# First-batch keys split into bf16 parts on VectorE, with a new merge order

### Which function is being tuned?

```python
# layer 1: two causal softmaxes over halves of the normalised, rotated heads
q = _apply_rotary(_rms_norm(q), cos, sin) * q_gain
k = _apply_rotary(_rms_norm(k), cos, sin)
a1 = _causal_attn(q1, k1, v1, scale, mask)
a2 = _causal_attn(q2, k2, v2, scale, mask)
y = jnp.concatenate([a1 - lp * a2, a1 + lp * a2], axis=-1)
...
# layer 2: 16 heads of 8, no mask
scores = jnp.einsum('bhqd,bhkd->bhqk', Q, K) / np.sqrt(Hd)
out = jnp.einsum('bhqk,bhkd->bhqd', jax.nn.softmax(scores, axis=-1), V)
```

### What was edited?

For batch 0, and there alone, the keys of layers 1 and 2 are split by VectorE, right behind the step that produces them, with its own semaphore `keys_done`; GpSimd splits the queries of that batch as before and skips the keys. SyncE waits for `keys_done` before it stores the key parts. The string MERGE is a new one: the same steps of the same streams, interleaved otherwise from its first line on.

```diff
+        def by_vector(b, n):
+            return b == 0 and n == 1
...
+        keys_done = signals("split_vector", 1)
...
+            def split(src, part, t):
+                dv.tensor_copy(part[:, 0, :], src).then_inc(*vstep.up())
+                dv.wait_ge(*vstep.now())
+                dv.tensor_tensor(t, src, part[:, 0, :], ALU.subtract).then_inc(*vstep.up())
+                dv.wait_ge(*vstep.now())
+                dv.tensor_copy(part[:, 1, :], t).then_inc(*vstep.up())
+                dv.wait_ge(*vstep.now())
+                dv.tensor_tensor(t, t, part[:, 1, :], ALU.subtract).then_inc(*vstep.up())
+                dv.wait_ge(*vstep.now())
+                return dv.tensor_copy(part[:, 2, :], t)
...
@@ VectorE, nrm1
+                if by_vector(b, n):
+                    for w in kpart.free(1, b) + tF.free("hq", 1, b, n):
+                        dv.wait_ge(*w)
+                    dv.wait_ge(*nrm_mul.at(b, n))
+                    split(u, kpart(1, b), tF("hq", 1, b, n)).then_inc(*keys_done.up(1, b))
+                    tF.give(("hq", 1, b, n), keys_done.now())
+                    tU.give((b, n), keys_done.now())
...
@@ VectorE, qk2
+                if by_vector(b, n):
+                    for w in kpart.free(2, b) + tF.free("hq", 2, b, n):
+                        dv.wait_ge(*w)
+                    dv.wait_ge(*qk2_b.at(b, n))
+                    split(t, kpart(2, b), tF("hq", 2, b, n)).then_inc(*keys_done.up(2, b))
+                    tF.give(("qk2", b, n), keys_done.now())
+                    tF.give(("hq", 2, b, n), keys_done.now())
...
@@ GpSimd, nrm1 and qk2
+                if by_vector(b, n):
+                    return
...
@@ SyncE, stack
-                sy.wait_ge(*part_done.at(lay, b, 1))
+                sy.wait_ge(*(keys_done.at(lay, b) if by_vector(b, 1) else part_done.at(lay, b, 1)))
```

More of the change, by code:

```diff
@@ L27 @@
 MERGE = (
[L28 to L51, removed]
+    "11al2al2c2l2clcl2c2l3c2lc2l2cl3cl2cl4cl2cl5clc2lc2lb3cb3j4cj2bcbcbjc2j2cjcj2c3j2cjcjc2jbcb6cb4c3jcjc"
@@ new lines @@
+    "jcj2cb2cb2cj2cj4clcb2cl3jl3cjb2ljl3j2lbl2j2l2j2l2b3jl7j3lj5lcj3cjb7c2bl2jcjcjc2j7c2b3cb3j7c2jbjb3j3c"
+    "2jc2j6cbjb3j2cjcjb3j7cj2blj2c3jc2jb2cjcj4c2b2l2j2cjc4j7c4lj2l2j2ljclclcj2l3cl2clj2c5lbcl2bj2cjbjcj2l"
+    "c2jcj4cb2j3cbjl2jlj2lbjbl2j2l3jblb4jc2bjl2jajljljb2jab4jlbajlbljl5jl5jljljcj2bj2djd2ja2dabjbdb2jb3jb"
+    "djdb4ja3jbjb4jcjeb2jbajb2jc2eb2e3jea3jbejecjbje2jeje2jc4j2ejae2j3ejcea3ea2ea2e2c2ececd4c7ed6ed4ec7ec"
+    "33ecec2ece3d4c2bcdbdc2bcb2c2bk2bdk2bc2bk4bkc2bd2bck2bk2bk2bd2b2ekc2bcbebebceke2bdbek2bk2bekbc2bcbece"
@@ new lines @@
+    "c2bkebkbed2bkebebcb2ebk2bc2bk2bkbd2beke2bekb2e2bk2bde2bekbebece2be2c2beke2bkece2cbebebkb2ec2b2edkbec"
+    "bebebke2beke2bebebkebebcecbebke2bekb2ek2ebce2becbkebcbebeckecbebebecebeb2e2bekecbek2ebeb2ecb2ebke2be"
+    "ceceke2b2ek2ekec2edk2cdece3cekededk2bebc2bce2bcbk2b2e2bkbk2bebebkbcbce2cbebke2bke2bec2bekbc2b2cbk2bc"
+    "b2ebck2bcebckbkb2c2bc2bk2bdbekc2beke2becbe2ce2b2cbkbeck2becebeb2ceckebk2bcbcbebkebcbeb4cbecebkbke2be"
+    "kb2e2bcebebck2bcbkb2cbdck2bkbebecebebcbcb2ekbeb2cebkbcbekebcecbec2bcecebkbc2ebkebeke2bcbece3cecbe2ce"
@@ new lines @@
+    "2becbkeke2bekcebedcb2e2cece3c2ekec2b2ebebebececbe3cbebeke2cbe2bekbekecekcek2c2e2ck2ekc2b2e2bebebkbcb"
+    "cbebk2bcbebebkc2bebkebebke2bcebcbe2ck2ce2bk2bc2be2cbkbe2bcekcbcbckbebkc2b2ebcbecbk2bcb2c2bc2kbcbebce"
+    "bke2bkecbcb2ebcdcbcbek2cbcec2bekbebe2b2ekbebk2e2bke2bebebeke2be2bebebkebeke2b2ebeb2ek2beb2k2bc2b2e2b"
+    "k2b2ebkb2eb2eb2e2bebk2eke2bek6bcbekebebebk4bckbeakbk4bcabebecbkakekckcdcadkbdba2bk4bk2bk2bd2bkbad4bk"
+    "bebekbebebk2b2ebkbebe2bke2bebkebebdbeba2b2e2kbebebkebe2bebk2b2ek2bedbebkb2e2bk2b2ebkbebe2bke2bebebeb"
@@ new lines @@
+    "kb2ebkbebekbebebkebe2bebk2b2e2bekbebekbdebebkbebebkbebebke2be2beke2beaebek2beabeke2bk2b2ebebd2bkbebk"
+    "e2beke2bece2bkbebkbebe2be2bekekbekbdbkebdbebk2bekekbebek2e2bde2bekebebcbebeke2b2e2beke2beke2bekebeba"
+    "b2ekb2ebe2b2e2beke2b2ebkebebkb2e2bekde2bede2bekb2e2bekebebab2e2bkebkbebec2b2eke2beaebebkek2e2bkebebk"
+    "bcbekbebk2bd2ebkb2e2bedbebeke2beke2bedebkebebkbebebebkbebe2b2ebkebek2e2bcebke2bke2b2e2bekebebe2b2e2b"
+    "ek2b2eke2bekb2ebke2b2e2bekeb2ebcebebd2beak2ekek2ekcebebk2be2bekbe2b2ebke2b2e2b2e2bek2e2bk2e2bkebebke"
@@ L54 @@
+    "2b2e2b2e2bekebebaebebk2ekebebebe2beke2bekbebebeke2b2e2b2e2beke2bekebebebkebebabkebc2bak2ba2bkbckac2k"
+    "2bgb2ckbfbk2bc2b2gbcbkbfbgbk2bf2bkbabkfbfbcbk2bgba2bk2bgbk2bfbk2bfkbk2bgbf2bfbck2bgbf2bk2bk2bfa2bfkb"
+    "kbg2bk2bgbg2bkbgckhfk2hgkfhk2chacfhahgaf2cichcgicichicg2hi2cicih2ci2chi2ch2cihihci5ci2ci2ci3cic")
 class Semaphore:
```

### What does the profiler show before the change?

The page is one execution under the profiler, slowest core; times in us unless marked ns, Lnnn a source line. Parts: engine busy times, 40 slices in busy tenths (PEclk is TensorE's granted clock), DMA queues, the critical chain, the costliest instruction groups (busy, mean ns, idle before and its releaser), DMA issues.

```text
span 1366.2 us, 23571 instructions
## 1 busy us (share of the span) xinstructions
PE 1228.6 (90%) x9142; PEld 719.5 (53%) x9142; DVE 898.5 (66%) x1855; ACT 693.8 (51%) x1678; POOL 306.5 (22%) x309
## 2 busy tenths in 40 slices
PE   7967878989998877799999989998899998899998
PEld 4534556767566553565667666744344332234565
DVE  4688644545677778467855667586388886584476
ACT  2553447857655410265346534553565665476621
POOL 1232450000235217411101102076022222001000
PEclk9988989999998986799999999999999999899999
DMA  7100213432004012242533452321330302001000
GB/s 232 49 1 1 66 59 108 125 93 63 22 19 80 23 37 79 76 106 62 114 89 103 129 136 92 107 66 44 50 65 12 70 15 51 11 0 31 1 8 24
DMA packets 65243, 86.11 MB, mean 63 GB/s; under 512 B 9838, under 2 KB 49518, under 8 KB 63470
## 3 DMA queue, kind: packets, MB, share of 16 engines
q1 hardware_dynamic: 61036, 76.21, 21.3%
q0 software_dynamic: 4096, 8.40, 2.1%
HBM read 62.10 MB, written 22.48 MB: 62 GB/s over the span
## 4 chain that ended last, share of the span: by engine, by line
PE 63%; issue 11%; DVE 9%; DMA 6%; POOL 6%; ACT 2%; SPq 2%; POOLq 0%; DVEq 0%; ACTq 0%
PE psB L419 30%; PE psA L419 27%; POOL slots_x L1918 4%; PE psB L423 4%; DMA arena<-scr2k 2%; PE psA L423 2%; DVE mx L1447 1%; ACT pbuf L1780 1%; DMA wA<-slots_x 1%; DMA arena<-slots_x 1%; DMA arena<-scr1k 1%; DVE arena L1076 1%; SPq L2022 1%; DMA scr1k<-arena 1%; DMA wA<-in_moe 1%
## 5 line engine op out<-in xcount | busy, mean ns | idle before, releaser
L1780 ACT ACTIVATE pbuf<-psA 128x512 f32<-128x512 f32 (+3 forms) x768 | 351.2, 489 | 236.0 <-PE psA L419 228.4
L1447 DVE TENSOR_REDUCE mx<-psA 128x1 f32<-128x512 f32 (+3 forms) x520 | 325.3, 661 | 97.1 <-PE psA L419 95.2
L419 PE MATMUL psA<-arena 64*64 64x128 f32 (+6 forms) x1504 | 191.4, 288 | 3.9 <-ACT pbuf L1780 1.8
L1694 ACT ACTIVATE pbuf<-psA,st,rq 128x128 f32<-128x128 f32 x256 | 113.7, 459 | 73.3 <-DVE st L1159 72.0
L419 PEld LDWEIGHTS psA<-arena 64*64 64x64 f32 (+3 forms) x1504 | 106.8, 131 | 78.8 <-ACT pbuf L1780 32.2
L419 PE MATMUL psB<-pbuf,arena 128*64 128x128 f32 (+4 forms) x1536 | 129.5, 387 | 2.5 <-ACT pbuf L1706 2.2
L419 PE MATMUL psA<-arena,w 96*128 96x512 bf16 (+4 forms) x320 | 111.0, 398 | 17.4 <-DMA arena<-scr2k 16.0
L419 PE MATMUL psA<-w_mdiagT,w_identb 128*128 128x128 bf16 x512 | 109.1, 222 | 0.0
L419 PE MATMUL psB<-xf,wA 128*128 128x128 f32 x624 | 92.8, 292 | 4.4 <-DMA wA<-in_moe 3.7
L1931 POOL DMA_INDIRECT tH<-slots_y,slot_i x64 | 64.3, 1005 | 117.1 <-DMA slots_y<-tH 98.4
L419 PEld LDWEIGHTS psB<-xf,wA 128*128 128x128 f32 x624 | 80.6, 200 | 13.3 <-issue 6.1
(11 more groups left out here) (317 smaller groups left out, 2238.2 us busy)
## 6 DMA issues: line engine op xcount, KB each, us to landing
wA<-in_moe SPq DMA_DIRECT2D x39, 576.0 KB, 3.6
wA<-in_moe SPq DMA_DIRECT2D x39, 256.0 KB, 2.9
slots_x<-wA SPq DMA_DIRECT2D x20, 256.0 KB, 3.7
slots_y<-tH SPq DMA_DIRECT2D x18, 256.0 KB, 3.6
wA<-slots_x SPq DMA_DIRECT2D x15, 256.0 KB, 3.8
arena<-scr2k SPq DMA_DIRECT2D x48, 64.0 KB
scr1q<-arena SPq DMA_DIRECT2D x4, 384.0 KB, 4.9
scr1k<-arena SPq DMA_DIRECT2D x4, 384.0 KB, 4.3
```

Of the source, the lines that this page charges most:

```text
L419: return pe.matmul(out, lhsT, rhs, start=start, stop=stop, skip_group_check=True)
L1447: dv.tensor_reduce(m[:, t, h:h + c], maxb(lay, b, n)("mx", lay, b, n)[:, 0:c * k].rearrange("p (c k) -> p c k", c=c), AX.X, ALU.max) \
L1694: a = ac.activation(sm[:, k, :], S[:, P * k:P * k + P], ACT.Exp, bias=st[:, 4 + k:5 + k], scale=rq(b)[:, 4 * h + k, kv, x:x + 1], accum_ou ...
L1780: ac.activation(pb(lay, b, s, j)[:, 0:T - q0_], scoreb("ex", lay, b, s, j)[:, 0:T - q0_], ACT.Exp, bias=0.0, scale=1.0) \
```

### How long did it take before?

| | |
|---|---|
| runs | 1372.33, 1363.07, 1376.3 us; median 1372.33 |
| profiled execution | 1368.0 us, span 1366.2 us |
| TensorE matmul busy | 1228.6 us (90%) |
| VectorE busy | 898.5 us (66%) |
| ScalarE busy | 693.8 us (51%) |
| GpSimd busy | 306.5 us (22%) |
| granted TensorE clock, mean | 0.945 |
| chain that ended last | TensorE 63%, issue 11%, VectorE 9%, DMA 6%, GpSimd 6% |

### What happened to the run time?

The edit cost 1.1% of the run time.

| | before | changed kernel |
|---|---|---|
| median | 1368.16 us (10 runs) | 1383.85 us (10 runs) |
| lowest, highest | 1363.07, 1376.3 | 1381.22, 1387.0 |
| span of the profiled execution | 1366.2 us | 1386.4 us |
| TensorE matmul busy | 1228.6 us | 1240.9 us |
| VectorE busy | 898.5 us | 908.9 us |

The kernel became slower: the ratio to the kernel before is 1.0112, 95% interval 1.0089 to 1.0135, which is 0.0112 x 1368 = 15 us. The median of before has moved from 1372.33 to 1368.16 since the prediction, with seven more runs. The profiled execution of the changed kernel took 1388.24 us, 4 us over its median, and had the lowest clock of its twelve runs; the other eleven had 0.932 to 0.937.

What follows compares the result with a forecast made beforehand. Where the change acts, the prediction took TensorE to be short of stacked keys and queries for a layer's first batch. Sum: 1372.3 - 6.3 (split) + 1 (VectorE work) - 3 (new order) = 1364 us, range 1348 to 1378.

Steps and rivals of the forecast that it cites:

- the order was priced at a gain of 3 us: Whole program: the new step order, mostly the same pattern slightly moved, gains 3 us as steps can follow the earlier stacks.
- The rival named in the prediction: Other three batches, both layers: new order opens waits, 23 us, ending at 1388; slower by over 1% had chance 0.11.
- the relief of 6.3 us from the split: First batch, stacked layers 1 and 2: TensorE's standing shrinks by 2.8 and 3.5 us, 6.3 us in all.
- a charge of 1 us: Layer 0's last softmax rows and two feed-forward tails: 7 us of added VectorE work costs 1 us in all.
- both chains of store and reload: First batch's key parts in layers 1 and 2: leaving for memory and reloading shift by 3.3 to 3.5 us.
- The bound: First batch's key split on VectorE: five steps, priced at 0.708 us per 128x512 product, take at most 3.5 us.

### Why was the prediction wrong?

**The main cause: the new order of the steps.** The forecast was 1364 us and the kernel takes 1383.85 (ratio 1.0112, 1.0089 to 1.0135). The forecast started from 1372.3 us, and ten runs of the kernel before have a median of 1368.16: counted from there, a gain of 8.3 us was forecast and a loss of 15 us measured. The new order alone, with every split left on GpSimd, makes the kernel 1.82% slower (1.0163 to 1.0201), 25 us. The split alone, in the old order, changes nothing that can be seen (0.9999, 0.9976 to 1.0022). In the new order the split gives back 0.7%. That leaves the 1.1% that was measured.

**The step that failed worst: the order was priced at a gain of 3 us.** It was said to be mostly the same pattern slightly moved, so that steps could follow the earlier stacks. No row stood behind that. By the two strings, half of the 2585 steps do stand within three places of where they stood, and 275 moved by more than ten; slightly moved was no reason for a small price, and none for a gain. Each engine takes its work strictly in the order given, so moving a step a few places puts it behind other waits. Two places show it. In layer 1 the product that yields the first batch's keys came behind softmax steps of layer 0 and ran at 434.14 instead of 419.95. In layer 2 the keys' bias came behind a feed-forward part, 6.7 us after the queries' instead of 2.0. TensorE's waits before the first stacked matmuls grew from 2.80 to 5.72 and from 4.93 to 12.37 us. With these three steps moved forward again the kernel took 1.0075 of the time before instead of 1.0112: about one third of the loss.

**The rest of the loss is spread.** With the new order in the first 680 of the 2585 steps alone the kernel was 0.52% slower, with it in the other 1905 alone 0.66%, the split on VectorE in both; together 1.18%, all of the change, with 0.3% to 0.4% of uncertainty in each. In the first part TensorE waits 11.5 us in two waits for the choice of experts, against 0.5 before: the new order puts the step that needs it almost directly behind the step that works it out. All four kernels with this part have the 11.5 us, and those with the old first part at most 0.7. In the second part the traces show a wait of 9.5 to 9.8 us for the expert tokens, where the longest was 2.7 before: the new order has SyncE issue the stack of batch 3 and two weight loads first. On the other side a wait of 11.1 us at the last stack of layer 2 vanished. No run took the wait for the choice or that for the tokens out alone, so their shares are read from the traces and not shown. The rival named in the prediction was that the new order opens waits for stacks at the other three batches, worth 23 us, and ends at 1388. It had the right cause, the order, and the wrong places. The changed kernel has one such wait at another batch, 1.8 us; its waits for stacks grew at the first batch, where I had counted 6.3 us of relief, and the other long ones are for tokens and for the choice of experts. That the order alone costs 25 us, close to those 23, is luck.

**The second step that failed: the relief of 6.3 us from the split, at a charge of 1 us.** The prediction moved both chains of store and reload by 3.3 to 3.5 us and took 6.3 us of TensorE's standing away, for a charge of 1 us. With the split alone in the old order the key parts left 1.3 and 3.9 us sooner (426.12 and 949.60 instead of 427.44 and 953.52); counted from the step that makes the keys, 2.5 and 2.6 us sooner. Both waits, 2.80 and 4.93 us, vanished. The charge was mis-sized: TensorE stood 2.86 us (1.23 before) and 3.92 us (none before) earlier on instead, for a softmax product and a cast of gates that VectorE did after the split. I had argued that TensorE was about to stand there anyway. It had work queued whose inputs came from VectorE, and the idle time lay only at the end of it.

**The split took 4.3 us, not at most 3.5, where the queries were split at the same time.** The bound came from the mean of 64 products, 708 ns, of which most ran with nothing on GpSimd; their median is 692 ns, and the one beside a GpSimd subtraction took 1.63 us. Beside GpSimd's split the first subtraction took 1.52 us instead of 0.69. In the changed kernel, where the product came so late that GpSimd was done, all five steps took 2.8 us.

**A lower TensorE clock is part of the loss, and the forecast had no term for it.** The profiled execution of the changed kernel is 20.2 us longer than that of the kernel before. TensorE is idle for 7.9 us of that; for 12.3 us it is busy longer with the same 9142 matmuls, at a mean granted clock of 0.929 against 0.945. At the long waits the clock falls to the lower of its two levels, 1.2 instead of 2.4 GHz. In the changed kernel the mean over the stretch is 0.52 of full speed from 832 to 846, where the wait of 9.8 us ends at 840, and 0.52 from 996 to 1010, where that of 12.37 us ends at 1003.84; in the kernel before it is 0.52 from 1160 to 1174, where its wait of 11.12 us ends at 1166.79. But it also fell from 306 to 313 in the changed kernel, with no wait of TensorE above 0.2 us from 287 on. So how much of the clock's share comes from the new waits is not shown. The kernel before varies with it too: of its 42 runs beside the experiments, the nine with a clock of 0.935 to 0.940 took 1369.88 to 1378.27 us, the sixteen with 0.945 or more 1361.05 to 1369.39.

**The clock doesn't rank the kernels.** The order alone, the slowest kernel of all, had clocks of 0.934 to 0.938, no lower than the changed kernel's. There the loss is idle time above all: in its profiled span of 1393.5 us TensorE stands idle for 168.6 us, against 137.6 before. Its trace lacks 19 records of a matmul that takes 0.40 us, which makes at least 161 us idle. The longest wait is 14.74 us, for the first sum of 16 gathers of expert outputs; the gathers stood behind the keys' split in GpSimd's queue. That is also why the split paid in the new order: it let GpSimd begin the gathers 6.7 us sooner. In the old order it could not: with the split alone GpSimd stood 7.05 us for a result of VectorE, and began the gathers at 432.90, against 431.25 before. Here L1910 is the step that stood, and L1964 the first gather:

```profile
431.68 1.04 POOL L1910 TENSOR_TENSOR sm<-sm,w_ohalf 128x4 f32<-128x4 f32 x1 [7.05 <-DVE sm L1055]
432.90 1.03 POOL L1964 DMA_INDIRECT tH<-slots_y,slot_i  x1 [0.19 <-issue]
```

**What stays open:** how the loss of either part divides among its waits, how much of the lower clock the new waits cause, and how much the late keys cost by themselves. With the three steps put late in the old order the kernel was 1.0015 of the time before (0.9977 to 1.0053), against 0.9999 with them early.

### What carries over to other kernels?

A change of the issue order is a change of its own, and it can outweigh the part that has a name: time it apart, and look first at which producer of a DMA chain now stands behind someone else's wait on its in-order engine. When work moves to another engine to shorten a wait, ask what the idle engine would have run before that wait and who feeds it; if it is the engine that took the work, the wait can move instead of shrinking. The same off-loading was worth nothing that can be seen in one order and 0.7% in another, because what it frees (here GpSimd, for its gathers) matters only where something stands behind it.

### What did the runs show of the hardware that was not expected?

VectorE and GpSimd slow each other on SBUF operands in these traces. With GpSimd in its own split, a VectorE subtraction of 128x512 f32 from SBUF took 1.52 us (0.69 with GpSimd idle) and casts to bf16 0.72 to 0.81 us (0.43); in the new order with the first keys early one cast, beside a GpSimd subtraction, took 1.22 us. The key product just before the split, with one operand in PSUM, took 0.69 us beside GpSimd as well as without.

```profile
421.14 0.69 DVE L1426 TENSOR_TENSOR arena<-arena,psB 128x512 f32<-128x512 f32 x1 [1.21 <-PE psB L427]
421.87 0.73 DVE L1013 CAST arena<-arena 128x512 bf16<-128x512 f32 x1
422.63 1.52 DVE L1015 TENSOR_TENSOR tF<-arena 128x512 f32<-128x512 f32 x1
...
420.48 1.16 POOL L1867 TENSOR_TENSOR tF<-arena 128x512 f32<-128x512 f32 x1
421.70 0.61 POOL L1869 CAST arena<-tF 128x512 bf16<-128x512 f32 x1
422.39 1.21 POOL L1871 TENSOR_TENSOR tF<-tF,arena 128x512 f32<-128x512 f32 x1
423.67 0.95 POOL L1873 CAST arena<-tF 128x512 bf16<-128x512 f32 x1
```

These are both engines in the run with the split alone, layer 1. GpSimd's last cast takes 0.95 us where 0.61 is usual. The Trainium skill, "GPSIMD Engine Reference", section "Specifications", says that the two engines share their SBUF interfaces, with contention when a VectorE instruction has two SBUF inputs or runs in a two-port mode. The traces agree for the subtraction, which has two SBUF inputs: 1.52 against 0.69 us. The casts have one SBUF input and slow down as well, and no run here shows whether they use such a mode.
